# Degrees gathered by tile on TensorE, dense chunks written one at a time, and a three-tile first block in a graph-plus-FFN kernel

## The chip, the core and the metric

The kernel runs on one NeuronCore of a Trainium2 chip. The metric is the device time of one execution in microseconds: 1091.48 us, the median of three runs (1091.08 to 1091.6).

The engines are named as in the profile: PE is TensorE, DVE VectorE, ACT ScalarE, POOL GpSimd, SP SyncE. Each works through its own list of instructions in order and waits on semaphores. PSUM is the memory that PE writes; SBUF holds all else.

## The reference

The input `x` has 3125 rows of 256 numbers; 50000 weighted edges lead from node `src` to node `dst`, sorted by `dst`. Two graph layers are followed by a feed-forward network of eight experts:

```python
ew = jnp.clip(jnp.abs(_safe(edge_weight.reshape(-1))), 1e-06, None)
deg = jax.ops.segment_sum(ew, col, num_segments=N) + 1.0
dis = jax.lax.rsqrt(deg)
for W, b, g, be in ((W1, b1, ln_g1, ln_b1), (W2, b2, ln_g2, ln_b2)):
    h_res = h
    xw = h @ W
    msg = (dis[row] * ew * dis[col])[:, None] * xw[row]
    agg = jax.ops.segment_sum(msg, col, num_segments=N)
    h = agg + (dis * dis)[:, None] * xw + b
    h = relu(layernorm(h, g, be)) + h_res
...
w = softmax(mean(x, axis=0) @ Wr + br)           # eight gates per row
h = relu(bn(einsum('bfd,edh->bfeh', x, W1) + b1))
h = relu(bn(einsum('bfeh,ehk->bfek', h, W2) + b2))
y = einsum('bfeh,ehd->bfed', h, Wo) + bo
out = x1 + einsum('bfed,fe->bfd', y, w)
```

All inputs are float32, and the kernel works in float32: the FFN as three products of a high and a low part.

## The kernel before

**Tiles, groups, chunks.** The nodes make 25 tiles of 128 rows. The edges make 56 groups of 7 chunks of 128 edges (`G`, `C`). Both layers walk the 35 last groups from the end (`OG`), one step `i` for a group, 245 chunks in a layer: POOL fetches the 128 source rows of a chunk with an indirect DMA (L669) into one of the 14 slots of `ring`, DVE makes a weighted one-hot matrix of the targets (L1550), PE multiplies them into `psE` (L1035), and DVE adds a group's sum to `agg` (L1613). POOL may run at most 14 chunks ahead of PE, since a slot has to be used before it is filled again.

**The dense part.** The edges of the first four tiles (`DT`, 24 groups, 168 chunks) are not gathered. Each chunk becomes a matrix over source tile and target, which is added to the dense matrix `dense_A`: ACT builds the wide one-hot (`early_lo`, two instructions, L799 and L801), DVE the source one-hot (L1558), PE multiplies them (L1055) into one of two banks of `psY`, and DVE adds the bank to `dense_A` (L1580, "take"). The window of targets is `width` columns for each of 25 tiles. The 7 chunks of a group go in parts of 2, 2, 2 and 1 (`PARTS`), one bank and one take for a part; chunks of a part of two need the width of two chunks, between 3 and 20, the last chunk needs 3 to 12. PE waits for the take before the last one when a part begins. 7 or 8 dense chunks stand in each of the steps 0 to 21. Later `dense_A` is multiplied with the table of the first layer (`apply_first`, L1065) and of the second (`apply_second`, L1073, in `apply_early` and `apply_rest`).

**The setup.** PE turns the edge lists from rows into columns; DVE makes statistics of `x`, the one-hots for the degrees in four batches, and the smallest and largest target of groups and parts (`spans`). A matmul with `shift16` (L993) spreads the degree sums; DVE then selects by tile with `tsel`, an array of 25 x 56 (L1392, L1453, L1455), and gets `dis` from it. ACT and DVE scale the table by `dis`, SP stores it, and only then can POOL gather. `dense_A` lies over early buffers; ACT clears it in two halves (L745, L743), the second one after the table is scaled.

**The turn.** After the last gathered chunk of layer 1 the last block of tiles (4, 1 tile) is normalised and multiplied with the second weight matrix, its table rows are stored, and `apply_rest` multiplies `dense_A` with the tiles 3, 5, 6 (`LATE_TILES`) and 4 (`LAST_TILES`). The dense sums go to `agg`, and the first block of the second layer runs through layer norm and FFN.

**Layer 2 and FFN.** `B2` lists the blocks of tiles: (0, 2), (21, 4), (17, 4), (13, 4), (9, 4), (5, 4), (2, 3), first tile and count. A block runs through eight experts `e`: hidden layer 2 of expert `e`, hidden layer 1 of `e + 1`, then y. ACT applies the ReLU (L875) and makes the high part (L878), DVE the low part (L1828), PE multiplies (L1161) and DVE adds y to `acc` (L1902). Between them stand the gathered chunks of layer 2 and the layer norm of the next block, at fixed experts. The order is written out by hand, engine by engine.

## Time and profile before

| What | Value |
|---|---|
| median of the runs | 1091.48 us |
| the profiled execution: its time, its span | 1090.9 us, 1089.0 us |
| PE busy | 941.4 us, 86% |
| DVE busy | 784.1 us, 72% |
| ACT busy | 607.9 us, 56% |
| POOL busy | 535.6 us, 49% |
| DMA packets, mean rate | 106.15 MB, 97 GB/s |

The busy shares are means over stages with different limits; the span has a setup, layer 1 (from 98 us on), a turn at 445 us, and the FFN with layer 2. A matmul of float32 shows as two records. Where an engine stands idle, the profile names what ended the wait; idle time of an engine that nothing waits for costs nothing. Times are positions in the profiled execution.

### The profile page before, as it was taken

To read this page: it belongs to the slowest core of one execution; us is meant where nothing else is said; L and a number is where in the kernel's file an instruction comes from. 1 tells how busy PE (TensorE), PEld (TensorE's weight loads), DVE (VectorE), ACT (ScalarE), POOL (GpSimd) and SP (SyncE) were. 2 spreads that over 40 slices of the span, in tenths; PEclk is the share of its full clock that TensorE was granted. 3 is DMA by queue.
4 is the path that set the end of the run, shared out by engine and by line. 5 is a ranking of instruction groups with operands and counts; after the bars stand their busy time and mean duration, and the time that the engine had idled before them with its cause. 6 is when DMAs were issued, how large, how long until landed. Compare 5 with 4: busy or idle time off the path is not lost.

```text
span 1089.0 us, 16055 instructions
## 1 busy us (share of the span) xinstructions
PE 941.4 (86%) x5193; PEld 803.0 (74%) x5193; DVE 784.1 (72%) x2069; ACT 607.9 (56%) x1050; POOL 535.6 (49%) x567
## 2 busy tenths in 40 slices
PE   2951767799999899749689999999999999899897
PEld 1850646577777788547678888888888888787797
DVE  6886687866875886458667786787778687666554
ACT  3636887888991221152553646554554555566564
POOL 7502777777656777257625653565467632000000
PEclk9965999999999999969899999999999999999998
DMA  6208734443336474243222223223223411100000
GB/s 187 98 7 267 220 98 131 116 136 116 107 96 193 141 243 125 75 121 102 80 85 78 79 72 104 65 77 105 84 81 93 147 49 30 49 1 1 20 1 15
DMA packets 65424, 106.15 MB, mean 97 GB/s; under 512 B 10111, under 2 KB 49494, under 8 KB 65342
## 3 DMA queue, kind: packets, MB, share of 16 engines
q0 software_dynamic: 23520, 64.26, 20.4%
q1 hardware_dynamic: 41822, 40.87, 11.7%
q8 instruction: 44, 0.72, 0.3%
q14 instruction: 38, 0.31, 0.1%
HBM read 88.78 MB, written 16.31 MB: 96 GB/s over the span
## 4 chain that ended last, share of the span: by engine, by line
PE 57%; DVE 22%; ACT 8%; issue 5%; POOL 3%; DMA 3%; DVEq 0%; SPq 0%; ACTq 0%; POOLq 0%
PE psH L1161 18%; PE psE L1035 13%; PE psY L1161 8%; PE psY L1055 6%; PE psY L1073 4%; ACT hid L875 4%; PE psH L1065 3%; POOL ring L669 3%; DVE onehot L1550 2%; DMA ring<-table,srcs 2%; DVE hid_lo L1828 2%; ACT hid_hi L878 2%; PE psN L1115 2%; DVE acc L1902 2%; DVE stats L1622 1%
## 5 line engine op out<-in xcount | busy, mean ns | idle before, releaser
L669 POOL DMA_INDIRECT ring<-table,srcs x490 | 499.4, 1019 | 343.8 <-PE psE L1035 171.6
L1035 PE MATMUL psE<-ring,onehot 128*128 128x256 f32 x980 | 268.2, 389 | 46.1 <-DMA ring<-table,srcs 38.0
L875 ACT ACTIVATE hid<-psH,hid_b,hid_s 128x512 f32<-128x512 f32 (+2 forms) x224 | 162.7, 726 | 182.7 <-PE psH L1161 159.1
L1828 DVE TENSOR_TENSOR hid_lo<-hid,hid_hi 128x512 fp32r<-128x512 f32 (+2 forms) x224 | 140.2, 633 | 149.4 <-ACT hid_hi L878 149.1
L1035 PEld LDWEIGHTS psE<-ring,onehot 128*128 128x128 f32 x980 | 183.3, 193 | 81.1 <-issue 40.3
L1550 DVE TENSOR_SCALAR onehot<-iota,dm,ew 128x128 f32<-128x128 f32 x490 | 148.1, 353 | 1.7 <-issue 0.5
L1161 PE MATMUL psY<-w_hi,hid_hi 128*128 128x256 f32 x400 | 121.5, 304 | 20.4 <-DVE hid_lo L1828 20.4
L878 ACT ACTIVATE hid_hi<-hid 128x512 fp32r<-128x512 f32 (+2 forms) x224 | 131.2, 586 | 7.1
L1055 PE MATMUL psY<-early_lo,early_hi 128*128 128x100 f32 (+17 forms) x336 | 107.6, 409 | 17.3 <-DVE dense_A L1580 17.2
L1161 PE MATMUL psY<-w_hi,hid_lo 128*128 128x256 f32 x400 | 114.8, 287 | 0.0
L1161 PE MATMUL psY<-w_lo,hid_hi 128*128 128x256 f32 x400 | 114.8, 287 | 0.0
L801 ACT ACTIVATE early_lo<-early_lo,early_hi 128x100 f32<-128x100 f32 (+17 forms) x168 | 102.8, 612 | 5.6
L799 ACT ACTIVATE early_lo<-early_lo,early_hi 128x100 f32<-128x100 f32 (+17 forms) x168 | 85.7, 510 | 26.6 <-PE psY L1055 24.9
L1161 PEld LDWEIGHTS psY<-w_hi,hid_hi 128*128 128x128 f32 x400 | 77.8, 195 | 27.6 <-DVE hid_lo L1828 26.8
L1161 PE MATMUL psH<-hnT_hi,w_hi 128*128 128x512 f32 (+2 forms) x224 | 87.2, 389 | 4.9 <-ACT hid L875 4.9
L1055 PEld LDWEIGHTS psY<-early_lo,early_hi 128*128 128x128 f32 x336 | 64.9, 200 | 34.4 <-DVE dense_A L1580 24.2
L1161 PE MATMUL psH<-hid_hi,w_hi 128*128 128x512 f32 (+2 forms) x224 | 85.7, 383 | 3.6 <-DVE hid_lo L1828 3.6
L1902 DVE SCALAR_TENSOR_TENSOR acc<-psY,gate,acc 128x256 f32<-128x256 f32 x200 | 83.4, 476 | 7.2 <-PE psY L1161 5.9
L1161 PE MATMUL psH<-hnT_lo,w_hi 128*128 128x512 f32 (+2 forms) x224 | 84.8, 379 | 0.0
L1161 PE MATMUL psH<-hnT_hi,w_lo 128*128 128x512 f32 (+2 forms) x224 | 84.8, 379 | 0.0
L1161 PE MATMUL psH<-hid_hi,w_lo 128*128 128x512 f32 (+2 forms) x224 | 83.1, 371 | 0.0
L1161 PE MATMUL psH<-hid_lo,w_hi 128*128 128x512 f32 (+2 forms) x224 | 82.9, 370 | 0.0
(265 smaller groups left out, 1496.1 us busy)
## 6 DMA issues: line engine op xcount, KB each, us to landing
ring<-table,srcs POOLq DMA_INDIRECT x490, 2.8
early_lo<-in_L_ffn_W SPq DMA_DIRECT2D x16, 256.0 KB, 8.8
hn<-in_x SPq DMA_DIRECT2D x6, 512.0 KB, 8.9
normed<-hn SPq DMA_DIRECT2D x6, 512.0 KB, 3.0
table<-agg SPq DMA_DIRECT2D x6, 512.0 KB, 5.2
...
```

Source lines behind the costliest of these rows:

```text
L669: p.indirect_dma_start(ring[:, m % RING, :], None, table[layer], bass.IndirectOffsetOnAxis(ap=srcs[:, col:col + 1], axis=0)).then_inc(s_ga ...
L799: a.activation(oh, iota_d[:, 0:w], ACT.Abs, bias=nkey[:, g, cc:cc + 1]).then_inc(s_dense_abs, 1)
L801: a.activation(oh, oh, ACT.Relu, bias=ewd[:, g, cc:cc + 1], scale=newd[:, g, cc:cc + 1]).then_inc(s_dense_d, 1)
L875: a.activation(hid[:, m, 0:w], psH[:, m, 0:w], ACT.Relu, bias=hid_b[:, l, col:col + 1], scale=hid_s[:, l, col:col + 1]).then_inc(s_hid_fre ...
L878: a.activation(hid_hi[l][:, m, 0:w], hid[:, m, 0:w], ACT.Copy).then_inc(s_hid_hi, 1)
L1035: q.matmul(psE[:, m % 2, 0:D], onehot[:, mc % RING, :], ring[:, mc % RING, :], start=c == 0, stop=c == C - 1).then_inc(s_used, 1)
L1055: q.matmul(psY[:, p % 2, 0:w], one_hot_s[n % NS], one_hot_d[n % ND][:, 0:w], start=c == first, stop=c == first + count - 1).then_inc(s_den ...
L1073: return q.matmul(psY_f[:, t * D:(t + 1) * D], dense_A[:, j, t * T:(t + 1) * T], agg_t[:, j, :], start=j == EARLY_TILES[0] and t % 2 == 0, ...
L1161: last = q.matmul(ps, lhsT, rhs, start=start and i == 0, stop=stop and i == 2)
L1550: v.tensor_scalar(onehot[:, m % RING, :], iota[:, :], dm[:, col:col + 1], ew[:, col:col + 1], ALU.is_equal, ALU.mult).then_inc(s_oh, 1)
L1828: v.tensor_tensor(hid_lo[l][:, m, 0:w], hid[:, m, 0:w], hid_hi[l][:, m, 0:w].bitcast(F32), ALU.subtract).then_inc(s_hid_lo, 1)
L1902: last = v.scalar_tensor_tensor(acc[par][:, t, :], psY[:, u, (t % 2) * D:(t % 2 + 1) * D], gate[par][:, t, e:e + 1], acc[par][:, t, :], AL ...
```

## The change

It consists of edits in four places.

*Setup.* `shift16` and `tsel` go. The degree sums are transposed (eight small PE transposes), DVE splits each group's sums into those for its first tile and for the next (`deg_of`), and two matmuls with `to_tile` give the degrees by tile. `to_tile` and `first_node` are made in `spans`, which now takes the extremes of all 7 chunks instead of 4 parts. The statistics of the last nine tiles come before the edge work, the casts of the source indices go from DVE to ACT, eight instructions on the group masks go behind the scaling of the table, and ACT clears both halves of `dense_A` before `dis`.

*Dense part.* Each chunk is a part of its own: own bank, own take (168 instead of 96), the narrow width for all, 12 instead of 7 buffers for the wide one-hot.

*Turn.* `apply_rest` takes tiles 3 and 5 before the last transposes, tile 6 half before and half behind the last second-table matmul, and then tile 4. An `Exp` of one column stands behind the high part of `hnT`. Two pieces of low weights go before `hnT_low`.

*Blocks.* `B2` begins with (0, 3) and ends with (3, 2). In the first block the repair of bad values and the second norm stand half an expert later.

```diff
-PARTS = [(0, 2), (2, 2), (4, 2), (6, 1)]
-NPART = len(PARTS)
...
-WIDTH = [[width(g * ROW + (4 + 2 * a) * 128, (256, 128)[a]) for g in range(DG)] for a in range(2)]
-WIDTH_MAX = max(max(w) for w in WIDTH)
+WIDTH = [width(g * ROW + (C - 1) * 128, 128) for g in range(DG)]
+WIDTH_MAX = max(WIDTH)
 TILE_GROUPS = [ceil((mean + SIGMAS * dev) / ROW) for mean, dev in (edges_below(T * (t + 1)) for t in range(DT))]
-ND = C
+ND = 12
...
-B2 = [(0, 2), (21, 4), (17, 4), (13, 4), (9, 4), (5, 4), (2, 3)]
+B2 = [(0, 3), (21, 4), (17, 4), (13, 4), (9, 4), (5, 4), (3, 2)]
...
+            if p == 1:
+                act.wait_ge(s_src_in, 32)
+                a.activation(lsrc[:, ROW:2 * ROW], lsrc[:, 0:ROW].bitcast(I32), ACT.Copy).then_inc(s_early_act, 1)
+            if p == 2:
+                x_root(1, first_half, NT)
+            if p == 8:
+                act.wait_ge(s_cols, 3)
+                a.activation(in_groups(srcs), by_column(psY[:, 0, :]), ACT.Copy).then_inc(s_srcs, 1)
...
+        act.wait_ge(s_cols, 4)
+        act.wait_ge(s_A_clear, 5)
+        clear(half, NT * DN, half // 5)
+        act.sem_inc(s_early, 1)
...
+            a.activation(no_use[:, :], eps[:, 0:1], ACT.Exp).then_inc(s_table, 1)
...
+                if e == AT_RSTD + 1 and k == 0:
+                    norm(1, 1)
...
-            last = q.matmul(psY[:, 1, 320:320 + G], shift16[:, 112 - 16 * j:240 - 16 * j], deg1[:, :, j],
-                            start=j == 0, stop=j == 7)
+            last = q.transpose(psY[0:G, 1, 16 * j:16 * j + 16], deg1[:, :, j], ident[0:16, 0:16])
+        last.then_inc(s_cols, 1)
+        pe.wait_ge(s_deg_split, 1)
+        for h in range(2):
+            last = q.matmul(psY[:, 1, 320:320 + NT], deg_of[:, h, :], to_tile[:, h, :], start=h == 0, stop=h == 1)
...
-            k = part_of(c)
-            p = g * NPART + k
-            first, count = PARTS[k]
             if n == 0:
                 pe.wait_ge(s_dis, 1)
-            if c == first and p >= 2:
-                pe.wait_ge(s_dense_take, p - 1)
+            if n >= 2:
+                pe.wait_ge(s_dense_take, n - 1)
             pe.wait_ge(s_dense_d, n + 1)
             pe.wait_ge(s_dense_s, n + 1)
-            w = NT * part_width(g, k)
-            q.matmul(psY[:, p % 2, 0:w], one_hot_s[n % NS], one_hot_d[n % ND][:, 0:w], start=c == first,
-                     stop=c == first + count - 1).then_inc(s_dense_used, 1)
+            w = NT * WIDTH[n // C]
+            q.matmul(psY[:, n % 2, 0:w], one_hot_s[n % NS], one_hot_d[n % ND][:, 0:w], start=True,
+                     stop=True).then_inc(s_dense_used, 1)
...
-        def apply_rest(tiles):
+        def apply_rest(tiles, first=0, end=DT):
             for j in tiles:
-                for t in range(DT):
+                pe.wait_ge(s_own, 1 + [j in range(s, s + w) for s, w in B1].index(True))
+                for t in range(first, end):
                     last = apply_second(j, t)
             return last
...
-        pe.wait_ge(s_own, NB1 - 1)
         pe.wait_ge(s_take, OG)
-        apply_rest(LATE_TILES)
+        apply_rest(LATE_TILES[:-1])
         transpose_h(NB1 - 1)
+        apply_rest(LATE_TILES[-1:], 0, DT // 2)
         second_table(NB1 - 1)
-        pe.wait_ge(s_own, NB1)
+        apply_rest(LATE_TILES[-1:], DT // 2, DT)
         apply_rest(LAST_TILES).then_inc(s_apply, 1)
...
-            inside = ldst[:, 2 * ROW:3 * ROW]
-            pre(v.scalar_tensor_tensor(inside, dstf, NOWHERE - 1, dstf, ALU.is_lt, ALU.mult))
-            for i, (t, op) in enumerate(((dstf, ALU.min), (inside, ALU.max))):
-                o = i * NPART
-                pre(v.tensor_reduce(gext[:, o:o + 3], t[:, 0:6 * 128].rearrange("p (k n) -> p k n", k=3), AX.X, op))
-                pre(v.tensor_reduce(gext[:, o + 3:o + 4], t[:, 6 * 128:ROW], AX.X, op))
-                pre(v.tensor_reduce(gext[:, 2 * NPART + i:2 * NPART + i + 1], gext[:, o:o + NPART], AX.X, op))
-            dve.wait_ge(s_pool, 3)
+            for i, op in enumerate((ALU.min, ALU.max)):
+                o = i * C
+                if op == ALU.max:
+                    ends = dstf[:, REST // 128 * 128:ROW]
+                    pre(v.scalar_tensor_tensor(ends, ends, NOWHERE - 1, ends, ALU.is_lt, ALU.mult))
+                pre(v.tensor_reduce(gext[:, o:o + C], dstf.rearrange("p (k n) -> p k n", k=C), AX.X, op))
+                pre(v.tensor_reduce(gext[:, 2 * C + i:2 * C + i + 1], gext[:, o:o + C], AX.X, op))
+
+            for n, (op, mask) in enumerate(((ALU.bitwise_and, T - 1), (ALU.arith_shift_right, 7))):
+                pre(v.tensor_copy(first_int[:, 0:1], gext[:, 2 * C:2 * C + 1]))
+                pre(v.tensor_scalar(first_int[:, 1:2], first_int[:, 0:1], mask, None, op))
+                pre(v.tensor_copy(first_node[:, n:n + 1], first_int[:, 1:2]))
+            for n in range(2):
+                pre(v.tensor_scalar(to_tile[:, n, :], iota[0:G, 0:NT], float(n), first_node[:, 1:2], ALU.subtract,
+                                    ALU.is_equal))
...
         for b in range(4):
             x_stats(b)
+        dve.sem_inc(s_var_x, 1)
         x_rstd(0, 0, sum(n for _, n in XB[:4]))
+        for b in range(4, len(XB)):
+            x_stats(b)
+        dve.sem_inc(s_var_x, 1)
         destinations()
+        x_rstd(1, sum(n for _, n in XB[:4]), NT)
         weights()
         degree_onehots(0)
-        sources()
-        for b in range(4, len(XB)):
-            x_stats(b)
-        x_rstd(1, sum(n for _, n in XB[:4]), NT)
         degree_onehots(1)
-        tiles_and_sources()
+        tiles()
+        spans()
         degree_onehots(2)
-        spans()
         degree_onehots(3)
...
-        pre(v.tensor_copy(gint[:, 0, :], gmin))
-        pre(v.tensor_scalar(gint[:, 1, :], gint[:, 0, :], 127, None, ALU.bitwise_and))
-        pre(v.tensor_copy(r, gint[:, 1, :]))
-        pre(v.tensor_scalar(gint[:, 1, :], gint[:, 0, :], 7, None, ALU.arith_shift_right))
-        pre(v.tensor_copy(tile_g, gint[:, 1, :]))
-        pre(v.tensor_scalar(mask_hi[:, :], r, iota_p[:, :], None, ALU.is_gt))
-        pre(v.tensor_scalar(mask_lo[:, :], r, iota_p[:, :], None, ALU.is_le))
-        pre(v.tensor_tensor(tile_g, tile_g, mask_hi[:, :], ALU.add))
-
-        pre(v.tensor_tensor(tsel[:, :, :], tile_g.unsqueeze(1).broadcast_to([128, NT, G]),
-                            iota[:, 0:NT].unsqueeze(2).broadcast_to([128, NT, G]), ALU.is_equal))
...
+        dve.wait_ge(s_cols, 5)
+        for n, op in enumerate((ALU.is_ge, ALU.is_lt)):
+            last = v.scalar_tensor_tensor(deg_of[:, n, :], iota[0:G, :], first_node[:, 0:1], psY[0:G, 1, 0:T], op, ALU.mult)
+        last.then_inc(s_deg_split, 1)
...
-        pre(v.tensor_tensor(tsel[:, :, :], tsel[:, :, :],
-                            psY[:, 1, 320:320 + G].unsqueeze(1).broadcast_to([128, NT, G]), ALU.mult))
-        pre(v.tensor_reduce(deg[:, :], tsel[:, :, :], AX.X, ALU.add))
-        pre(v.scalar_tensor_tensor(deg[:, :], deg[:, :], flag[:, 1:2], degf[:, :], ALU.mult, ALU.add))
+        pre(v.scalar_tensor_tensor(deg[:, :], psY[:, 1, 320:320 + NT], flag[:, 1:2], degf[:, :], ALU.mult, ALU.add))
...
-                if n % C == sum(PARTS[k]) - 1:
-                    p, w = g * NPART + k, part_width(g, k)
-                    dve.wait_ge(s_dense_used, n + 1)
-                    if p == 0:
-                        dve.wait_ge(s_A_clear, A_CLEARS)
-                    else:
-                        dve.wait_ge(s_dense_take, p)
-                    part = dense_A[:, :, ds(bases[k][1], w)]
-                    v.tensor_tensor(part, part, psY[:, p % 2, 0:NT * w].rearrange("p (j d) -> p j d", d=w),
-                                    ALU.add).then_inc(s_dense_take, 1)
...
+                dve.wait_ge(s_dense_used, n + 1)
+                if n == 0:
+                    dve.wait_ge(s_A_clear, A_CLEARS)
+                else:
+                    dve.wait_ge(s_dense_take, n)
+                part = dense_A[:, :, ds(bases[k][1], w)]
+                v.tensor_tensor(part, part, psY[:, n % 2, 0:NT * w].rearrange("p (j d) -> p j d", d=w),
+                                ALU.add).then_inc(s_dense_take, 1)
...
+        low_weights(8)
+        low_weights(9)
         hnT_low(0)
         v.memset(acc[1][:, BT - 1, :], 0.0).then_inc(s_acc_clear, 1)
-        low_weights(8)
+        low_weights(10)
...
+                if k == 0 and e == conv_at(0) + 1:
+                    clear_bad(nn)
...
-                if k == 0 and e < 3:
-                    low_weights(9 + e)
+                if k == 0 and e == 0:
+                    low_weights(11)
...
-                    clean_conv(nn)
+                    find_bad(nn)
+                    if k > 0:
+                        clear_bad(nn)
```

The instructions of VectorE from the first use of the degrees to the scaling of the table (`agg<-agg,dis`), before:

```order
L1453 TENSOR_TENSOR tsel<-tsel,psY 128x1400
L1455 TENSOR_REDUCE deg<-tsel 128x25
L1456 SCALAR_TENSOR_TENSOR deg<-deg,flag,degf 128x25
L1264 RECIPROCAL dis<-dis 128x25
L1265 SCALAR_TENSOR_TENSOR newton<-deg,dis 128x25
L1266 SCALAR_TENSOR_TENSOR newton<-newton,dis 128x25
L1267 TENSOR_SCALAR newton<-newton 128x25
L1268 TENSOR_TENSOR dis<-dis,newton 128x25
L1464 TENSOR_TENSOR agg<-agg,dis 128x1024 x3
L1464 TENSOR_TENSOR agg<-agg,dis 128x256
L1468 TENSOR_TENSOR gnum<-gnum,low 128x56
L1469 CAST gint<-gnum 128x56
```

and of the same place after the change:

```order
L1441 SCALAR_TENSOR_TENSOR deg<-psY,flag,degf 128x25
L1257 RECIPROCAL dis<-dis 128x25
L1258 SCALAR_TENSOR_TENSOR newton<-deg,dis 128x25
L1259 SCALAR_TENSOR_TENSOR newton<-newton,dis 128x25
L1260 TENSOR_SCALAR newton<-newton 128x25
L1261 TENSOR_TENSOR dis<-dis,newton 128x25
L1449 TENSOR_TENSOR agg<-agg,dis 128x1024 x3
L1449 TENSOR_TENSOR agg<-agg,dis 128x256
L1453 CAST gint<-gnum 128x56
L1454 TENSOR_SCALAR gint<-gint 128x56
L1455 CAST gnum<-gint 128x56
L1456 TENSOR_SCALAR gint<-gint 128x56
```

The two instructions on `tsel` are gone, and instructions that stood earlier (`gint`) now follow the scaling.

VectorE in the dense part, beside the layer norm of a block (`hc`), while it adds to `dense_A`; `early_hi` is the source one-hot. Before:

```order
L1550 TENSOR_SCALAR onehot<-iota,dm,ew 128x128
L1558 TENSOR_SCALAR early_hi<-iota,early_hi 128x128 x2
L1677 SCALAR_TENSOR_TENSOR hc<-hc 128x1024
L1550 TENSOR_SCALAR onehot<-iota,dm,ew 128x128
L1558 TENSOR_SCALAR early_hi<-iota,early_hi 128x128
L1580 ISA
L1580 TENSOR_TENSOR dense_A<-dense_A,psY 128x25x12
L1683 SCALAR_TENSOR_TENSOR hc<-hc,h_res 128x1024
L1550 TENSOR_SCALAR onehot<-iota,dm,ew 128x128
L1558 TENSOR_SCALAR early_hi<-iota,early_hi 128x128
L1550 TENSOR_SCALAR onehot<-iota,dm,ew 128x128
L1558 TENSOR_SCALAR early_hi<-iota,early_hi 128x128
```

and at the same place after the change:

```order
L1660 SCALAR_TENSOR_TENSOR hc<-hc 128x1024
L1535 TENSOR_SCALAR onehot<-iota,dm,ew 128x128
L1543 TENSOR_SCALAR early_hi<-iota,early_hi 128x128
L1563 ISA
L1563 TENSOR_TENSOR dense_A<-dense_A,psY 128x25x8
L1666 SCALAR_TENSOR_TENSOR hc<-hc,h_res 128x1024
L1535 TENSOR_SCALAR onehot<-iota,dm,ew 128x128
L1543 TENSOR_SCALAR early_hi<-iota,early_hi 128x128
L1563 ISA
L1563 TENSOR_TENSOR dense_A<-dense_A,psY 128x25x8
L1535 TENSOR_SCALAR onehot<-iota,dm,ew 128x128
L1543 TENSOR_SCALAR early_hi<-iota,early_hi 128x128
```

Each source one-hot is now followed by a take of its own, of 25 x 8 columns instead of one of 25 x 12 for two.

TensorE at the turn: `psE` is the last gathered chunk, `psN` and `psH` take table and transposes of the last blocks, `psY` is the dense matrix times the table. Before:

```order
L1035 MATMUL psE<-ring,onehot 128x256
L1073 MATMUL psY<-agg,dense_A 128x256
L1035 MATMUL psE<-ring,onehot 128x256
L1073 MATMUL psY<-agg,dense_A 128x256 x2
L1115 MATMUL psN<-gW_sb,hT 128x256 x4
L1073 MATMUL psY<-agg,dense_A 128x256 x12
L1105 MATMUL psH<-ident,hc 128x128 x2
L1115 MATMUL psH<-gW_sb,hT 128x256 x2
L1073 MATMUL psY<-agg,dense_A 128x256 x4
```

and after the change:

```order
L1065 MATMUL psY<-agg,dense_A 128x256
L1031 MATMUL psE<-ring,onehot 128x256
L1065 MATMUL psY<-agg,dense_A 128x256 x2
L1108 MATMUL psN<-gW_sb,hT 128x256 x4
L1065 MATMUL psY<-agg,dense_A 128x256 x8
L1098 MATMUL psH<-ident,hc 128x128 x2
L1065 MATMUL psY<-agg,dense_A 128x256 x2
L1108 MATMUL psH<-gW_sb,hT 128x256 x2
L1065 MATMUL psY<-agg,dense_A 128x256 x6
```

Twelve matmuls stood as one piece before the transposes of the last block; eight do so now, and the other four are split round its table.

## Rows read from the trace of the kernel before

**Rows 1.** Stretches: busy us (x instructions) of PE, PEld, DVE, ACT, POOL; clock, DMA.
```profile
98.00:250.00 152.00, 116.32 (x507) 92.98 (x508) 111.25 (x373) 125.88 (x257) 117.06 (x114) 0.92 0.50 152
250.00:345.00 95.00, 93.98 (x372) 69.60 (x371) 69.26 (x204) 73.97 (x121) 58.52 (x59) 1.00 0.40 118
345.00:441.00 96.00, 93.16 (x443) 81.75 (x442) 69.41 (x188) 17.70 (x33) 73.12 (x74) 1.00 0.57 173
480.00:563.00 83.00, 68.60 (x410) 60.36 (x410) 59.33 (x164) 39.44 (x80) 47.00 (x46) 0.92 0.30 87
563.00:1000.00 437.00, 424.71 (x2337) 370.33 (x2336) 325.38 (x788) 244.55 (x370) 190.85 (x186) 0.99 0.25 73
```
**Rows 2.** Timeline of DVE in the setup: start, us, instruction, [idle before].
```profile
33.07 0.61 DVE L1298 CAST lsrc<-lsrc 56x896 f32<-56x896 int32 x1
...
41.51 0.21 DVE L1264 RECIPROCAL rstd<-rstd 128x9 f32<-128x9 f32 x1 [3.11 <-ACT rstd L689]
...
70.39 1.62 DVE L1392 TENSOR_TENSOR tsel<-gnum,iota 128x1400 f32<-128x1400 f32 x1
...
79.31 1.61 DVE L1453 TENSOR_TENSOR tsel<-tsel,psY 128x1400 f32<-128x1400 f32 x1 [1.68 <-issue]
80.96 1.61 DVE L1455 TENSOR_REDUCE deg<-tsel 128x25 f32<-128x1400 f32 x1
82.61 0.25 DVE L1456 SCALAR_TENSOR_TENSOR deg<-deg,flag,degf 128x25 f32<-128x25 f32 x1
```
**Rows 3.** Group: the last batch of degree matmuls on PE (busy, mean ns).
```profile
L976 PE MATMUL psY<-ohw,oh_b 128*16 128x24 bf16 x98 | 2.6, 178 | 1.9 <-DVE ohw L1357 1.9
```
**Rows 4.** Timeline of POOL: the first gather of layer 1 and of layer 2.
```profile
98.43 1.17 POOL L669 DMA_INDIRECT ring<-table,srcs  x1 [29.50 <-issue]
...
460.29 0.94 POOL L669 DMA_INDIRECT ring<-table,srcs  x1 [19.92 <-DMA table<-t2st]
```
**Rows 5.** Waits between 250 and 345 us: total, times, longest.
```profile
POOL ring L669 <- PE psE L1035: 22.8, 18, 3.3
```
**Rows 6.** Waits of PE between 98 and 250 us.
```profile
PE psY L1055 <- DVE dense_A L1580: 16.2, 12, 2.2
```
**Rows 7.** Timeline of PE at 297 us, two pieces that follow each other.
```profile
297.60 1.59 PE L1055 MATMUL psY<-early_lo,early_hi 128*128 128x425 f32 x4
299.03 0.59 PE L1065 MATMUL psH<-early_hi,dense_A 128*128 128x256 f32 x2
```
**Rows 8.** Groups by form: dense takes of DVE, two widths.
```profile
L1580 DVE TENSOR_TENSOR dense_A<-dense_A,psY 128x100 f32 x9 | 2.3, 256 | 2.4 <-PE psY L1055 2.4
L1580 DVE TENSOR_TENSOR dense_A<-dense_A,psY 128x500 f32 x3 | 2.0, 673 | 1.4 <-PE psY L1055 1.3
```
**Rows 9.** Chain of waits at the turn: start, us, what.
```profile
448.14 7.13 PE psY L1073 x24
...
460.09 0.70 DVE agg L1590
...
479.81 2.76 PE psH L1161 x12
```
**Rows 10.** Timeline of DVE: the same instruction for one tile and for two.
```profile
448.42 0.43 DVE L1669 TENSOR_TENSOR hc<-hc,gvec 128x256 f32<-128x256 f32 x1 [0.33 <-ACT hc L785]
...
466.86 0.69 DVE L1669 TENSOR_TENSOR hc<-hc,gvec 128x512 f32<-128x512 f32 x1 [1.16 <-ACT hc L785]
```
**Rows 11.** Timeline of ACT before the first exponentials.
```profile
480.71 1.28 ACT L862 ACT_TABLE_LOAD   x1 [3.56 <-DVE logit L1805]
```
**Rows 12.** Chain of waits in the last block: one round of an expert.
```profile
1058.30 4.36 PE psH L1161 x24
1062.66 2.23 PE psY L1161 x18
```
**Rows 13.** Groups by form: ACT's two parts of a hidden half, two tiles.
```profile
L875 ACT ACTIVATE hid<-psH,hid_b,hid_s 128x256 f32<-128x256 f32 x32 | 17.8, 555 | 30.4 <-PE psH L1161 23.3 <-DVE hid_lo L1828 6.8
L878 ACT ACTIVATE hid_hi<-hid 128x256 fp32r<-128x256 f32 x32 | 13.3, 417 | 1.0
```

142 lines of the change are left out of this document (62 added, 80 removed).

## The prediction

> **What bounds the kernel now.** I began with the stretches [rows 1], because the shares of the whole span mix stages with different limits. In each the reader is to see which engine has no room. From 98 to 250 us PE is busy 116.3 of 152 us, so nothing in the core's own arithmetic fills the time; from 250 to 345 PE is busy 93.98 of 95; from 345 to 441, when the dense part is over, 93.2 of 96, at one gather per 1.30 us (74 in 96). In the first block of the FFN (480 to 563) PE is busy 68.6 of 83, which leaves 14.4 us idle, and from 563 to 1000 it is busy 424.7 of 437: there nothing but PE's own work counts. Then I read what waits for what. The first gather starts at 98.43, after a long wait [rows 4], and POOL then issues its gathers until 440.4 (the first of layer 2 at 460.29 less 19.92 idle): 342 us for 245 gathers, where 1.30 us each would make 318. The missing time shows as POOL waiting for a slot that PE frees: 22.8 us in 18 waits between 250 and 345 [rows 5], of which 0.3 each is part of every issue, so 17.4 us of true stall. There PE is the bound and holds up the gathers. So layer 1 is: setup until the first gather, gathers, a PE-bound piece. The chain at the turn [rows 9] and in the last block [rows 12] gives the rest: both are latency, no full engine. The profiled execution has a span of 1089.0 us and a time of 1090.9, 1.9 around it; the median of the runs is 0.6 above. All sums are made against 1090.9.
>
> **Setup.** The chain runs through DVE. Removed from it: three passes over 1400 columns, 1.62 + 1.61 + 1.61 = 4.84 us; the wait of 3.11 us before the `rstd` of the last nine tiles, since the destinations now stand between the statistics and it; two casts of 0.61 that go to ACT, 1.2; eight small instructions on `gint` and masks that move behind the scaling, at 0.25 each (the price of the small one at 82.61) 2.0 [rows 2]. Together 11.1 us. Added: wider reductions in `spans` against fewer, +0.6 (estimate); eight small instructions for `first_node` and `to_tile`, 2.0; `deg_of`, two small ones, 0.5; and a wait. The last batch of degree matmuls takes PE 2.6 us [rows 3], and the instructions that lay beside it on DVE are gone; also eight transposes, the split and two matmuls go from engine to engine. It costs 0 if other work still covers it and 2.6 if nothing does; I take 1.7, as little cover is left. Sum of added 4.8; net **-6.3**. Bounds: if the 3.11 wait returns in another place, about -3; if the exposed wait is nothing and ACT's casts were late before, -9. The moved 2.0 us on DVE are hidden by the table's store and the landing of the first gather. The second clear of `dense_A` runs before `dis` on ACT, where ACT waits. The first gather should start near 92.1.
>
> **Dense part.** PE's time per column is 1.59 us for two matmuls of 425 columns, the next one starting 1.43 us after: 1.43 / 850 = 1.68 ns [rows 7]. Over the 24 groups the widths in the code sum to 272 for the parts of two and 178 for single chunks; six chunks of each group get narrower, 6 x 25 x 94 = 14,100 columns x 1.68 ns = 23.7 us less on PE. Where gathers pace, that is worth nothing. The last 11 groups, which fall in 250 to 345, have 9,900 of these columns: 16.6 us, and there PE is full and POOL stalled 17.4.
> On DVE the takes cost more. 100 columns take 0.256 us and 500 take 0.673 [rows 8]: 1.04 ns a column and 0.15 fixed. 72 more takes are 10.8 us, and the columns go from (3 x 272 + 178) x 25 = 24,850 to 7 x 178 x 25 = 31,150, 6.5 us: **+17.4 us on DVE**. Half of it falls in the late piece: 69.3 + 8.7 = 78 busy of some 83 us (95 less the saving). An engine busy to 94% with PE coupled to it at two banks (PE may now be one chunk ahead, not a part of two) won't give all of it. I take **-12**, about seven tenths of the 17.4, with bounds -17.4 (all stalls gone) and, for the other end, the rival D below.
> The Trainium skill, "VectorE: DVE Perf Modes", section "The TRN2 errata — SBUF-src ops pay a fixed extra latency per instruction", speaks against this edit: it puts 120 cycles at 0.96 GHz, 0.125 us, on each VectorE instruction that reads PSUM, and advises tiles of at least 512 elements, where this change goes from up to 500 to at most 300. The trace agrees on the fixed part (0.15). By the page's figure the 72 takes would cost 9.0 us instead of 10.8, an estimate that leaves the sum as it is; that its advice decides is rival A.
>
> **Turn.** The twelve matmuls of tiles 3, 5, 6 start at 448.14, when the rows of the block of 5 and 6 are there, and hold PE for 7.13 us; the last block's transposes stand behind them, and the dense sum starts at 460.09 [rows 9]. Now tile 3 starts at once, tile 5 when its rows are there, then the transposes, and tile 6 goes into the two gaps round the last table. The four matmuls of tile 3 (1.7 us at 256 x 1.68 ns each) leave the path, and the last tile's transposes come some 3.5 us earlier; four of tile 6's lie in gaps that were idle. I take **-5.1**: 460.1 becomes 455.0 in today's times. Bounds -2 (only tile 3 gains) to -7.1 (all twelve hidden). The first gather of layer 2 moves with it.
>
> **The first block has three tiles instead of two.** From 460.09 to 479.81 a chain runs through the layer norm with no cover. A third tile adds 0.26 us to each whole-block DVE instruction (0.69 for two, 0.43 for one [rows 10]), some 12 of them: 3.1; two normalisations of a tile on ACT at 0.555, and the high part, about 0.3 more (estimate from 0.417 for 256 columns) [rows 13], 1.4; on PE four more router matmuls and two transposes, six at 0.23, 1.4 (the twelve of `psH` took 2.76, 0.23 each [rows 9]); the per-tile statistics 0.8. Sum **+6.7**, bounds 4.5 and 9. The `Exp` put before it takes the table load of 1.28 us [rows 11] off the path: **-1.3** (0 if the hidden work waits elsewhere).
>
> **Inside the first block.** PE's price of a tile: a round of the last block (three tiles) holds 4.36 + 2.23 = 6.59 us [rows 12]; for two tiles the 24 + 12 matmuls at 0.12 (the 18 of y, of 256 columns, took 0.124 each) make 4.32. A tile is 2.27 x 8 = 18.1 us, and PE had 14.4 idle: no less than +3.7 if all idle time is filled. In the first three experts the tile comes on top, 6.6, less 2 of waits for gathers; in the other five DVE and ACT, now longer, add about 1.2 each, 6: together 10.9. Against this stand what leaves DVE in that block: low weights -1.2, the repair half an expert later -1.3, the norm -2.5. I take **+6**, bounds 3.7 and 14.
>
> **Last block, two tiles instead of three.** No gathers lie beside it. Before: 8 x 6.59 [rows 12]. After: PE 4.32; ACT four parts at 0.555 + 0.417 = 3.9 [rows 13], with DVE's low part behind each before PE goes on. I take 4.9 a round, 8 x (6.59 - 4.9) = **-13.5**; bounds 4.32 (-18.2) and, if latency stays as it is, 5.9 (-5.5). The middle blocks hold as many tiles as before and are full of PE: 0.
>
> **Sum.** -6.3 - 12 - 5.1 + 6.7 - 1.3 + 6 - 13.5 = -25.5; 1090.9 - 25.5 = 1065.4, and 0.6 for the median: **1066.0**. Its own range, with the bounds not all at one end, is 1056 to 1078.
>
> **Rivals.**
> A. *DVE holds the dense part.* The takes fill DVE and PE waits for them in place of its own columns; POOL's stall of 17.4 hardly shrinks, b is -3: 1075. For it: 94% busy DVE. Against: what ended the idle time before the takes was PE, not the other way round [rows 8].
> B. *All of it fits.* POOL's stalls vanish (-17.4) and the first block grows by no more than 3.7, with the last at 4.4: -5.4 - 2.3 - 4 = 11.7 under the forecast, 1054. For it: gathers at 1.30 us are shown in 345 to 441. Against: DVE as above.
> C. *The moved tile buys nothing.* The first block grows by what the last one loses, 13 to 14, instead of 6: 1074. For it: DVE (59.3) and ACT are no longer free beside gathers there; against: 14.4 us of idle PE.
> D. *Slower.* Every take now stands behind the wide instructions of the layer norm (1024 columns). Before, PE waited 12 times 1.35 us for a take between 98 and 250 [rows 6], while a part of two gave it two chunks of lead. If each of the 22 dense steps gets two more such waits, that is 44 x 1.35 = 59 us; PE's idle 36 us up to 250, of which 16 stay for present waits, take 20, the saving 16.6, and +23 is left instead of -12: 1101. It decides from 37 more waits on (20 + 16.6 + 13.5 = 50 us), where the time is that of before. Against: the one-hots and takes now alternate one for one on DVE, so a bank is emptied sooner after a wide instruction.
>
> **How the numbers follow.** Forecast 0.55, A 0.15, B 0.12, C 0.10, D 0.08. Differences under 0.2% (2 us) are what a measurement of this kernel can't tell from none. Of D most is slower, a small part about equal; a mix of A and C with the poor end of the turn is still 8 us faster. So faster 0.90, same 0.03, slower 0.07. The range: from 1051, a little under B, to 1082, past A and C; D lies outside, with the far end of B.
>
> **What would show it.** The first gather at 92 (89.5 to 95.5). POOL's waits for PE in the late dense piece under 8 us instead of 22.8, and gathers of layer 1 done in some 330 us instead of 342; DVE's busy time in the dense part 17 us higher. PE's waits for `dense_A` are the point to see: more than 50 us in all would be D, POOL still waiting 15 or more with DVE over 95% would be A. At the turn 12 us from the last own rows of 5 and 6 (448.1) to the dense add should become 7. From the dense add to the first hidden matmul 25 us instead of 19.7, without a table load. Eight rounds at 4.9 in the last block, and a first block of about 89 us; over 95 would be C. The forecast is wrong if PE idles in the dense part more than now, or if the first block grows by more than 14.

## The result, and the profile after

| | before | after |
|---|---|---|
| median of the runs | 1091.28 us | 1082.88 us (1081.45 to 1084.18) |
| ratio after / before | | 0.9933, 95% interval 0.9921 to 0.9944 |
| profiled execution: time, span | 1090.9, 1089.0 | 1083.1, 1081.3 |

The change makes the kernel 8 us faster. Forecast were 25 us and a time of 1066.0, with a range from 1051 to 1082: the time lies just outside. The first thing to read is a ledger of positions: the same events in both traces, each stretch between two of them. It adds up to the difference of the spans.

| stretch | before | after | change | forecast |
|---|---|---|---|---|
| start to first gather | 98.4 | 92.5 | -5.9 | -6.3 |
| first to last gather of layer 1 | 341.0 | 351.0 | **+10.0** | **-12** |
| last gather to dense sum | 20.7 | 16.4 | -4.3 | -5.1 |
| dense sum to first hidden matmul | 19.7 | 26.1 | +6.4 | +6.7 |
| first hidden matmul to first y of the second block | 99.1 | 103.3 | +4.2 | +6, -1.3 |
| to first y of the sixth block | 378.3 | 376.5 | -1.8 | 0 |
| to the last y | 125.1 | 110.3 | -14.8 | -13.5 |
| last y to the end | 6.8 | 5.2 | -1.6 | 0 |

One line is wrong, by 22 us, and with its sign. The others hold within 2 us. The stretches of the changed kernel (the same view and columns as [rows 1]):

```profile
98.00:250.00 152.00, 118.75 (x497) 91.86 (x498) 114.33 (x398) 103.36 (x235) 108.90 (x109) 0.83 0.47 143
250.00:345.00 95.00, 83.95 (x363) 67.51 (x363) 74.02 (x230) 60.97 (x120) 55.23 (x58) 0.98 0.35 105
345.00:441.00 96.00, 93.21 (x436) 81.48 (x435) 69.75 (x191) 17.48 (x33) 73.78 (x73) 0.98 0.59 182
480.00:563.00 83.00, 74.47 (x416) 68.60 (x416) 59.95 (x151) 40.72 (x72) 44.21 (x45) 0.93 0.28 84
```

From 250 to 345 PE is busy 83.95 of 95 us where it was 93.98: the PE time is indeed shorter, but POOL has not gone faster with it: 55.2 us busy, 58.5 before. PE idles, and still it is PE that POOL waits for. (That PE idles more in the dense part was the forecast's own sign of being wrong.) What POOL and PE wait for there (waits: total, times, longest; first PE from 98 to 250 as in [rows 6], then both from 250 to 345 as in [rows 5]):

```profile
PE psY L1047 <- DVE dense_A L1563: 28.6, 30, 2.2
```
```profile
POOL ring L653 <- PE psE L1031: 31.9, 23, 4.0
...
PE psY L1047 <- DVE dense_A L1563: 11.0, 12, 1.7
...
DVE dense_A L1563 <- issue: 4.8, 3, 1.7
```

PE's waits for takes rose from 17.2 us (13 times) to 39.6 (42 times), POOL's for PE in this stretch from 22.8 to 31.9. The cause of PE's waits is in VectorE's own row for the stretch from 92 to 345 us, changed kernel and then parts of two (the run `pairs` below):

```profile
DVE dense_A L1563 <- PE psY L1047: 31.0, 43, 3.7
DVE dense_A L1563 <- issue: 14.6, 10, 2.4
```
```profile
DVE dense_A L1594 <- PE psY L1067: 41.8, 42, 3.7
```

In the changed kernel VectorE also stands 14.6 us ahead of takes with no releaser ("issue"). One such place, VectorE and then PE (timelines; in brackets the idle time before):

```profile
137.78 0.25 DVE L1563 TENSOR_TENSOR dense_A<-dense_A,psY 128x100 f32 x1
139.68 0.28 DVE L1563 TENSOR_TENSOR dense_A<-dense_A,psY 128x125 f32 x1 [1.66 <-issue]
```
```profile
138.44 0.60 PE L1031 MATMUL psE<-ring,onehot 128*128 128x256 f32 x2
140.02 0.37 PE L1047 MATMUL psY<-early_lo,early_hi 128*128 128x125 f32 x1 [0.98 <-DVE dense_A L1563]
```

The width goes from 100 to 125 columns: this is the first chunk of a group, and ahead of its take stands the load of the group's window starts from SBUF into seven registers of VectorE. Before the change it was a load of four, one chunk ahead of the take that used it. The engine's timeline and its busy time leave these loads out, but the view of their line shows them (durations in ns: shortest, median, longest; then the first and the last start), in the kernel before and in the changed one:

```profile
L1569 DVEq TENSOR_LOAD <-early_lo x24: 339/343/625, 100.6 to 329.2; - x24
```
```profile
L1555 DVEq TENSOR_LOAD <-early_lo x24: 1034/1624/2681, 95.9 to 333.3; - x24
```

The load of this place takes 1.63 us from 137.63 on, while the take in front of it ends at 138.03; so some 1.2 us of the load are uncovered, and VectorE stands 1.66 us in all.

The other stretches. First gather of layer 1, last one, first of layer 2 (compare [rows 4]):

```profile
92.51 1.16 POOL L653 DMA_INDIRECT ring<-table,srcs  x1 [19.34 <-issue]
...
443.52 0.95 POOL L653 DMA_INDIRECT ring<-table,srcs  x1 [0.30 <-PE psE L1031]
462.07 1.02 POOL L653 DMA_INDIRECT ring<-table,srcs  x1 [17.61 <-DMA table<-t2st]
```

The `rstd` of the last nine tiles no longer waits (3.11 before, [rows 2]). A new wait of 1.88 us for the last degree matmuls stands ahead of the reduction; the 1.69 us ahead of `deg` take the place of the 1.68 ahead of `tsel` in [rows 2]:

```profile
29.89 0.22 DVE L1257 RECIPROCAL rstd<-rstd 128x9 f32<-128x9 f32 x1
...
67.65 1.26 DVE L1381 TENSOR_REDUCE deg<-psE 16x168 f32<-16x504 f32 x2 [1.88 <-PE psY L969]
...
76.27 0.24 DVE L1441 SCALAR_TENSOR_TENSOR deg<-psY,flag,degf 128x25 f32<-128x25 f32 x1 [1.69 <-PE psY L990]
```

At the turn the dense matmuls fill the gaps (PE, against the 7.13 us in one piece of [rows 9]), and the dense sum starts at once behind them:

```profile
454.80 0.44 PE L1098 MATMUL psH<-ident,hc 128*128 128x128 f32 x2
455.08 1.03 PE L1065 MATMUL psY<-agg,dense_A 128*128 128x256 f32 x4
455.94 1.03 PE L1108 MATMUL psH<-gW_sb,hT 128*128 128x256 f32 x4
456.81 3.05 PE L1065 MATMUL psY<-agg,dense_A 128*128 128x256 f32 x12
```
```profile
459.89 0.95 DVE L1573 TENSOR_TENSOR agg<-agg,psY 128x768 f32<-128x768 f32 x1 [2.09 <-PE psY L1065]
```

But the first gather of layer 2 gained only 2.3 us against the last of layer 1: the last table store landed later (transfers at the turn: size, time from issue to landing; before, then after):

```profile
table<-t2st SPq DMA_DIRECT2D x1, 128.0 KB, 1.7
```
```profile
table<-t2st SPq DMA_DIRECT2D x1, 128.0 KB, 3.7
```

The table load of ACT ([rows 11]) did not go away: it stands before the new `Exp` now, at 482.23, directly behind the high part of `hnT`, and no longer after a wait.

```profile
482.23 1.28 ACT L848 ACT_TABLE_LOAD   x1
```

The last block's rounds take 5.26 us where [rows 12] shows 6.59; they are now carried by ACT, four pieces of `hid` at 0.91 spacing (chain of waits, one round):

```profile
1051.65 0.99 PE psH L1154 x6
1052.66 0.57 ACT hid L866
1053.58 0.56 ACT hid L866
1054.49 0.56 ACT hid L866
1055.39 0.56 ACT hid L866
1056.42 0.44 DVE hid_lo L1811
1056.90 1.00 PE psH L1154 x6
```

### The profile page after: what moved, and what is told of

It is laid out like the page before. It is cut to its first block, busy times and chain, and to the rows that moved or that the text cites. A ratio compares the mean times of both kernels' runs of the same rounds, so it can differ in the third digit from the quotient of the medians.

```text
span 1081.3 us, 16247 instructions
## 1 busy us (share of the span) xinstructions
PE 930.2 (86%) x5189; PEld 797.4 (74%) x5189; DVE 793.1 (73%) x2142; ACT 584.8 (54%) x1059; POOL 527.8 (49%) x545
## 3 DMA queue, kind: packets, MB, share of 16 engines
q1 hardware_dynamic: 41822, 40.87, 11.7%
## 4 chain that ended last, share of the span: by engine, by line
PE 45%; DVE 30%; ACT 11%; issue 9%; DVEq 2%; DMA 2%; POOL 1%; SPq 0%; ACTq 0%; POOLq 0%
PE psH L1154 14%; PE psE L1031 11%; PE psY L1154 6%; ACT hid L866 6%; PE psY L1065 3%; DVE onehot L1535 3%; PE psY L1047 3%; PE psH L1057 3%; DVE hid_lo L1811 2%; ACT hid_hi L869 2%; DVE dense_A L1563 2%; DVE acc L1889 2%; DVE early_hi L1543 2%; PE psN L1108 2%; DVE agg L1596 2%
## 5 line engine op out<-in xcount | busy, mean ns | idle before, releaser
L1031 PE MATMUL psE<-ring,onehot 128*128 128x256 f32 x980 | 275.6, 398 | 29.7 <-DVE onehot L1535 24.5
L1031 PEld LDWEIGHTS psE<-ring,onehot 128*128 128x128 f32 x980 | 188.1, 199 | 53.8 <-DVE onehot L1535 25.9
L1047 PE MATMUL psY<-early_lo,early_hi 128*128 128x100 f32 (+9 forms) x336 | 95.9, 375 | 39.8 <-DVE dense_A L1563 39.6
L791 ACT ACTIVATE early_lo<-early_lo,early_hi 128x100 f32<-128x100 f32 (+9 forms) x168 | 91.0, 542 | 5.6
L1563 DVE TENSOR_TENSOR dense_A<-dense_A,psY 128x100 f32 (+9 forms) x168 | 57.7, 344 | 48.0 <-PE psY L1047 31.0
```

Of the source, the lines that this page charges most:

```text
L791: a.activation(oh, oh, ACT.Relu, bias=ewd[:, g, cc:cc + 1], scale=newd[:, g, cc:cc + 1]).then_inc(s_dense_d, 1)
L1031: q.matmul(psE[:, m % 2, 0:D], onehot[:, mc % RING, :], ring[:, mc % RING, :], start=c == 0, stop=c == C - 1).then_inc(s_used, 1)
L1047: q.matmul(psY[:, n % 2, 0:w], one_hot_s[n % NS], one_hot_d[n % ND][:, 0:w], start=True, stop=True).then_inc(s_dense_used, 1)
L1563: v.tensor_tensor(part, part, psY[:, n % 2, 0:NT * w].rearrange("p (j d) -> p j d", d=w), ALU.add).then_inc(s_dense_take, 1)
```

## The experiments

All times are medians of four or five executions (`b2_old`: ten), each beside the kernel before, whose own medians go from 1090.0 to 1091.3 in these groups: a difference of 1 us between runs of two groups says nothing. "Gathers" is the time from the first to the last gather of layer 1 in the profiled execution: 341.0 before, 351.0 after. It scatters by some 2 us, so the medians decide.

**Is it the dense part, and it alone?** `pairs` is the changed kernel with the dense part of before, `dense_only` the kernel before with the new dense part. Both put all lines of the dense part from one version into the other; the core is

```diff
-            if n >= 2:
-                pe.wait_ge(s_dense_take, n - 1)
+            if c == first and p >= 2:
+                pe.wait_ge(s_dense_take, p - 1)
-            w = NT * WIDTH[n // C]
+            w = NT * part_width(g, k)
```

pairs: 

> The changed kernel with the dense part of before: parts of 2, 2, 2 and 1 chunks, the widths of before, seven buffers; setup, turn and blocks stay changed. In the changed kernel layer 1's gathers take 351.0 us from the first to the last, before 341.0. If the dense part alone made that difference (both theories), it is 341 here and the time 1073. If the earlier start of the gathers, or the moved setup, made it, the gathers stay near 351 and the time near 1083.

dense_only: 

> The kernel before with only the dense part changed (each chunk its own part and take, narrow widths, twelve buffers). If the dense part costs 10 us by itself (both theories): gathers 351 and time 1101. If it costs only together with the earlier start of the gathers: 341 and 1091.

Measured: `pairs` 1072.52 us (gathers 339.8), ratio to before 0.9837, interval 0.981 to 0.9863; `dense_only` 1100.69 (gathers 349.4), 1.0098, interval 1.007 to 1.0125. Both as expected: the new dense part costs 10 us in either surrounding, and without it the change is worth 17 us and not 8. A version with two chunks side by side in each bank, four places in all, was planned and has no measured time.

**Banks or VectorE's time?** `three` gives the dense chunks a third bank; `more_dve` puts 72 VectorE instructions without use (16.1 us by its trace) into the parts-of-two version; `pairs3` is that version with the third bank.

```diff
-            if n >= 2:
-                pe.wait_ge(s_dense_take, n - 1)
+            lead = 3 if n < THREE else 2
+            if n >= lead:
+                pe.wait_ge(s_dense_take, n - lead + 1)
```
```diff
+                if n % C != sum(PARTS[k]) - 1:
+                    v.tensor_scalar(idle[:, :], iota[:, 0:88], 1.0, None, ALU.add).then_inc(s_idle, 1)
```

three: 

> The changed kernel with a third PSUM bank for the dense chunks (the second bank of psH, free until the dense matrix is multiplied for tile 2), for the first 138 of 168 chunks: the same matmuls and takes, PE may be three chunks ahead. In the changed kernel PE waited 42 times, 39.6 us, for takes, and gathers took 351.0. Theory 1, coupling through two banks with one chunk each: waits under 20 us, gathers 334 to 342, time 1065 to 1074. Theory 2, VectorE's added time sets the pace: gathers 348 to 352, time 1080 to 1084.

more_dve: 

> The parts-of-two version with 72 idle VectorE instructions more (88 columns, about 0.24 us each, 17 us in all, no output), one beside each dense chunk that has no take of its own: the added VectorE time of the change without its coupling. Theory 1: each only delays what stands behind it by 0.24 us; gathers 340 to 344, time 1072 to 1077. Theory 2, VectorE's time is the cause: gathers 348 to 352, time 1081 to 1084.

pairs3: 

> The changed setup, turn and blocks with the dense part of before in parts of two, and the third bank for the first 78 of 96 parts. With parts of two PE waited 11 times, 13.8 us, for takes, and ran full from 250 us on. Theory 1 says that a third bank takes most of the 13.8 us, but before 250 us gathers pace anyway: gathers 336 to 340 (339.8 without), time 1069 to 1073. Theory 2: no change at all, 1072.5.

Measured: `three` 1080.7 (gathers 347.3), PE's waits for takes 32.4 instead of 39.6 us. Gathers and waits lie between the two theories, the time at the lower end of theory 2: a third bank helps by 2.2 us, no more. `more_dve` 1073.18 (340.7): 16 us of VectorE time cost 0.7, inside the noise. The price that rival A put on the takes is not there. `pairs3` 1070.06 (336.4), waits for takes 13.8 to 6.1: as theory 1 had it.

**Do PE and VectorE meet too often?** `narrow_pairs` keeps the narrow matmuls and takes but lets two chunks share a bank, and VectorE takes both in a row; `narrow3` adds the third bank.

```diff
+            q, o = n // 2, n % 2 * 256
+            return psY[:, q % 2, o:o + w]
...
+                for u in ((n - 1, n) if n < IN_PAIRS else (n,)):
```

narrow_pairs: 

> The changed kernel, the same narrow matmuls and the same 168 narrow takes, but two chunks share a bank (columns 0 and 256) and VectorE takes both in a row when the second is done (140 of 168 chunks; the others are too wide and stay alone). PE meets a take once in two chunks, as before the change. Theory 1 (PE and VectorE meet too often with one chunk between; narrow columns themselves help, added VectorE time is harmless): PE's waits for takes under 22 us instead of 39.6, gathers 326 to 336 us, time 1060 to 1069. Rival: narrow matmuls bring nothing, since takes and VectorE decide however they are grouped: gathers 339 to 351, time 1072 to 1083.

narrow3: 

> As narrow_pairs, with a third bank for the first 66 pairs. A third bank gave the parts-of-two version 3.4 us of gathers and the changed kernel 3.7. Theory 1: 2 to 4 us less than narrow_pairs, 1057 to 1067, if PE still waits for takes there; nothing if gathers pace by then.

Measured: 1086.8 (353.9) and 1083.2 (351.0). Theory 1 fell here: with as few meetings as in the fast version it is slower than the change. PE waits 27 times for a take, but 41.8 us in all, up to 4.1 at a time. A third bank is worth 3.6 us here. What slow and fast versions did not share was found by adding up VectorE's idle time without releaser between 95 and 345 us: 16.1 us in the changed kernel, 16.2 in `dense_only`, 15.1 in `three`, 18.0 in `narrow_pairs`; 0.7 before, 0.5 in `pairs`, 0.7 in `more_dve`, 0.5 in `pairs3`. It stands where the window starts are loaded. That made theory 3.

**The register loads.** `early_load` moves the load of seven starts behind the take of the fifth chunk of the group before; `late_load` is the parts-of-two version with its load of four directly ahead of the take; the other two combine.

```diff
-                if k == 0:
-                    regs = [dve.alloc_register(f"base{g}_{m}") for m in range(C)]
-                    dve.load(regs, base_i[0:1, g * C:(g + 1) * C])
...
+                if k == C - 3 and g + 1 < DG:
+                    load_bases(g + 1)
```
```diff
-                if n % C == 0:
+                if n % C == 1:
                     regs = [dve.alloc_register(f"base{g}_{m}") for m in range(NPART)]
```

early_load: 

> The changed kernel with one edit: the load of the seven window starts of a group into registers stands behind the take of the fifth chunk of the group before, and no longer directly ahead of the take that uses it. Same takes, same matmuls, same banks. Theory 3, exposed register loads: VectorE's idle time without releaser falls from 16.1 us to under 3, gathers from 351.0 to 336 to 343, time 1066 to 1076. Rival, takes and banks as they are: gathers 347 to 352, time 1079 to 1084.

late_load: 

> The parts-of-two version (1072.5, gathers 339.8) with the load of the four starts of a group one chunk later, directly ahead of the take that uses it. Theory 3: idle time without releaser rises from 0.5 to 8 to 16 us and gathers take 343 to 351, time 1076 to 1084. Rival: no change, 1072.5.

three_early: 

> early_load and the third bank together. If the third bank's 3.7 us is of its own kind (waits behind wide VectorE instructions): 3 to 4 us less than early_load. If it only covered the register loads: the same as early_load.

narrow3_early: 

> The narrow chunks in pairs, three banks, and the loads early. 351.0 without them. Theory 3: the loads were what hid the worth of the narrow columns; gathers 328 to 336, time 1058 to 1068. If narrow columns are worth nothing: 339 to 343, 1070 to 1076.

Measured: `early_load` 1078.9 (345.7): 4 us of the 10, between the ranges of theory 3 and of its rival. Its trace shows why: the standing time has hardly shrunk (15.5 us in all, where under 3 were expected); it has moved with the load, most of it to the one-hot behind it.

```profile
DVE onehot L1535 <- PE psE L1031: 8.6, 7, 1.5
DVE onehot L1535 <- issue: 8.1, 8, 1.7
DVE agg L1603 <- issue: 4.1, 3, 1.7
DVE hc L1645 <- issue: 2.6, 2, 1.4
```

`late_load` 1073.66 (340.0): no effect, where theory 3 had 1076 to 1084. It says little on theory 3: its loads of four take 0.34 us each (8.6 us in all), not 1.62, and VectorE waits 43.0 us for PE ahead of its takes, so they have room. `three_early` 1074.18 (340.0): 4.7 less than `early_load`, so the third bank is of its own kind. `narrow3_early` 1077.83 (345.7), 5.4 less than `narrow3`, above its range too.

**How large a load?**

```diff
-                if k == C - 3 and g + 1 < DG:
-                    load_bases(g + 1)
+                if n + 1 < DCH:
+                    load_bases(n + 1, 1)
```

pairs7: 

> The parts-of-two version (1072.5, gathers 339.8) whose load of window starts reads seven values in place of four, three of them unused. If the number of values is what stops VectorE for 1.5 us: idle time ahead of the one-hot behind the load, 24 times up to 1.5 us, gathers 342 to 347, time 1074 to 1080. If only the place or what follows counts: no change, 1072.5.

split_three: 

> three_early (1074.2, gathers 340.0) with the load of seven split into four and three, behind the takes of the sixth and third chunk. If loads of seven have a price that loads of four don't: gathers 333 to 337, time 1067 to 1071, and the narrow columns begin to show. If a load costs the same whatever its size: two loads instead of one, gathers 341 to 346, time 1075 to 1080.

single_three: 

> three_early with a load of one start behind every take, for the next chunk: 168 loads of one in place of 24 of seven. If the price goes by the number of values (about 0.21 us each): the same sum, spread out, gathers 337 to 342. If it goes by the load: far slower, over 360 us of gathers and 1095. If small loads are free: 333 to 337, 1067 to 1071.

Measured: `pairs7` 1072.02 (341.5), `split_three` 1076.74 (346.7, its executions 1073 to 1081), `single_three` 1068.36 (335.7), ratio 0.98, interval 0.9784 to 0.9817: the fastest of all, with 168 loads instead of 24. The views of the lines that load, in this order, say what a load of each kind took:

```profile
L1584 DVEq TENSOR_LOAD <-early_lo x24: 1023/1033/1631, 95.5 to 322.2; - x24
L1560 DVEq TENSOR_LOAD <-early_lo x48: 346/766/1772, 95.8 to 333.4; - x48
L1560 DVEq TENSOR_LOAD <-early_lo x168: 296/303/1011, 95.8 to 327.4; - x168
```

Taken one by one, these loads follow a pattern. One value takes 0.30 us and each further one about 0.22: three take 0.74, four 0.96, seven 1.62. But four values whose first has a number that four divides take only 0.34 together, and seven from such a place 1.03. The parts-of-two version always loads four from such a place; the changed kernel loads seven from 0, 7, 14 and so on, and only every fourth of its loads starts well. That answers what the three times left open.

`pairs7` reads seven from the good places: its loads take 25.7 us instead of 8.6, and VectorE's idle time without releaser rises from 0.5 to 7.5 us, without any cost in time: its waits for PE ahead of takes fall by as much, from 41.8 to 34.6 us, so such stops only use up time in which it would have waited. `split_three` pays 0.96 and 0.75 for most groups where the one load of seven had taken 1.62; in sum its loads got longer (39.5 us, 35.5 in `three_early`), so it could gain nothing. In `single_three` the loads add up to still more, 54.6 us, but a single one is over in 0.30. The idle time without releaser ahead of one-hots is 3.4 us in 12 pieces, none over 0.7; with all others it is 7.1 us in 19, and the longest, 1.5, stands behind a load of seven for the gathered part that is no part of this edit:

```profile
DVE agg L1612 <- PE psE L1038: 15.9, 9, 4.6
DVE dense_A L1579 <- PE psY L1057: 14.4, 18, 3.8
DVE onehot L1545 <- issue: 3.4, 12, 0.7
```

Of the three expectations for it the third (small loads free, 1067 to 1071) is met in time and gathers. The loads are not free, they are short: the first expectation had their price about right, and left out that short loads mostly end while VectorE still has work in hand.

**The turn, the Exp, the tile.**

`turn_old` is `pairs` with `apply_rest(LATE_TILES)` in one piece as before; `store_first` and `no_exp` are `pairs` with

```diff
-        vectors(1)
         store_t2(NB1 - 1)
+        vectors(1)
```
```diff
-            a.activation(no_use[:, :], eps[:, 0:1], ACT.Exp).then_inc(s_table, 1)
```

and `b2_old` is the changed kernel with

```diff
-B2 = [(0, 3), (21, 4), (17, 4), (13, 4), (9, 4), (5, 4), (3, 2)]
+B2 = [(0, 2), (21, 4), (17, 4), (13, 4), (9, 4), (5, 4), (2, 3)]
```

turn_old: 

> The parts-of-two version with the order at the turn as before (tiles 3, 5, 6 in one piece before the last transposes, 4 after the table). The forecast of the change gave the new order 5.1 us; the traces show the last own rows to the dense sum 4.7 us shorter, but the first gather of layer 2 only 2.7 earlier, since the last table store landed in 3.7 us and not 1.7. If the dense sum sets the start of the FFN: 1077. If the first gathers of layer 2 do: 1075.

store_first: 

> The parts-of-two version with the last table store queued on SP ahead of the three loads of layer norm vectors instead of behind them. In the changed kernel this store landed in 3.7 us, before in 1.7, and the first gather of layer 2 gained only 2.7 of the 4.7 us of the turn. If the loads in front of it cost the 2 us: the gap from last to first gather falls from 19.2 to about 17.3 us. But the vectors then come some 2 us later than the dense sum needs them, so time 1071 to 1075; 1072.5 without the edit.

no_exp: 

> The parts-of-two version without the Exp of one column ahead of the first block. The forecast gave it 1.3 us; if the table load is on the path, 1073.8, if ACT has idle time there, 1072.5.

b2_old: 

> The changed kernel with the blocks of before: two tiles first, three last. By the positions in the two traces the third tile cost 6.4 us in the first chain and 4.2 in the first block, and gave back 14.8 in the last block and 3.4 beside it: net gain 7.6, so 1090 here. If the gain is the turn's and not the tile's: 1083. Forecast before the run of the change: 0.8 net, 1084.

Measured: `turn_old` 1078.48, 6.0 more than `pairs` (forecast 5.1), and 1.5 above the higher of the two expectations. By position the dense sum comes 3.0 us later behind the last gather than in `pairs` (19.9 us, 16.9) and the first gather of layer 2 0.9 us (20.2, 19.2): the turn is right in sign and near its size, and of the two it is the dense sum that decides. `store_first` 1075.68, just above its range: the gap from last to first gather is 17.1 instead of 19.2 us, so the three loads ahead of the store did cost 2 us, but the time is 3.2 worse, since layer norm now waits for its vectors (4.22 us behind the dense sum, where it had waited 0.30 in `pairs`). `no_exp` 1073.2: 0.7 more than `pairs`, not to be told from none. `b2_old` 1085.43: the third tile is worth 2.5 us, not 7.6. My expectation had charged the tile only what remained in the first block after the other edits had made that shorter. With the old blocks the last gather to the second block's first y takes 131.5 us (145.8 with three tiles, 139.5 before), and from there to the end 510.2 (492.0): 14.2 lost, where I had counted 10.6, and 18.2 won, as I had counted. Net 4.0 in these two executions, 2.5 in the medians.

## Why the prediction was wrong

**Setup, -6.3: right.** -5.9. The exposed wait for the last degree batch, taken as 1.7, shows as 1.88 ahead of the reduction.

**Dense part, -12: wrong, +10.** VectorE's added time, +17.4, was counted rightly: its takes went from 40.5 to 57.7 us. Three steps of the term failed, one after the other:

- "PE's time ... 23.7 us less". PE's busy time on dense matmuls fell by 11.7 (107.6 to 95.9). Between 98 and 250 us the granted clock, which goes between two levels of 1.2 and 2.4 GHz, was 0.83 of full speed where it had been 0.92, while PE's waits for takes there went from 12 to 30. Of the records of dense matmuls 19 began at the lower level before and 66 after; against the median of their width at the upper level they took 3.5 and 12.5 us longer. By this estimate the clock is up to 9 of the missing 12 us, less what such records overlap. The step counted columns at the price of one row at 297 us, with the clock at the upper level.
- "I take -12, about seven tenths". The seven tenths were a discount for VectorE's load, 94% by count. VectorE was never full (74.0 of 95 us), and `more_dve` shows that 16 us more of it cost nothing in the parts-of-two version. What costs is where a take comes late: PE is at most one chunk ahead of a take, and such a delay passes on to PE, then to the ring, then to POOL.
- The register loads were not priced at all. The order of the changed kernel had them in plain sight, a load directly ahead of the first take of each group. I counted only what the profile counts as busy; there a load shows as idle time with no releaser, and only the view of its line has its duration. By that view the loads take 37.1 us after the change and 8.5 before: 28.6 us more on VectorE, beside the 17.4 that were counted.

Moving the loads gives back 4.0 us (`early_load`), the third bank then 4.7 (`three_early`), loads of one another 5.8 (`single_three`). That is 14.5 together, more than the 10; the third bank is worth 2.5 to the fast version too (`pairs3`). Rival D, 59 us of waits behind wide instructions and slower as a whole, had the right engine pair and the right sign for the dense part, at too high a price: 29 waits more and not 44, 22 us and not 59. Its own 37 waits as the point of decision were not reached, and the whole stayed faster. Rival A had the saving hidden for a wrong reason, VectorE's work. Weighed with it was the Trainium skill, "VectorE: DVE Perf Modes", section "The TRN2 errata — SBUF-src ops pay a fixed extra latency per instruction", with a fixed cost of 120 cycles for an instruction that reads PSUM and its advice against small tiles. The trace agrees with a fixed cost of that kind: the takes, 185 columns in the mean, last 344 ns where those of the kernel before, 259 in the mean, lasted 422, which makes about 0.15 us fixed (the page's 120 cycles at 0.96 GHz are 0.125). But the advice did not decide: the best version with 168 small takes is as fast as the best one with 96.

A rival that no run separates is the clock. While the gathers of layer 1 go on it is at the lower level for 22 us in the kernel before and 31 in `pairs`, for 64 in the changed kernel and 43 in `single_three`. It does not put the versions in order (`narrow3` has 54 us of it and gathers of 351.0, `three_early` 49 and 340.0), but some part of the 10 us may be its.

**Are narrow columns worth anything?** With the best surroundings found for each, singles (1068.36) and parts of two (1070.06) differ by 1.7 us; against their own runs of the kernel before both are at 0.98, and their intervals overlap. The 16.6 us of late PE columns, on which the term rested, have not turned up in any version. In `single_three` PE still waits 28.6 us for takes, in `pairs3` 6.1. That this is what eats them is likely and not shown; a version with narrow columns and no such waits was not found.

**Turn, -5.1: right** (-4.3 in the ledger; by `turn_old` 6.0 in the medians and 3.0 by position), but the forecast that "the first gather of layer 2 moves with it" holds by half, because of the store. **Three tiles first: right as a sum.** The chain was +6.7 and measured +6.4. The block was +6 less 1.3 and measured +4.2; `b2_old` splits this into 9.0 for the tile (10.9 forecast) and -4.7 for the other edits in that block (-5.0 and -1.3 forecast). The `Exp` measured 0.7, inside the noise. The terms given for the tile, 6.6 less 2 and 6, make 10.6 and not 10.9, which changes nothing. **Last block, -13.5: the number right, -14.8, in part by luck.** A round takes 5.26 us and not 4.9, and eight of these make 10.6. From the last block's first y on the gain is 9.2 us; the other 5.5 lies in the sixth block, ahead of the short last block and beside a shorter layer norm, which the forecast did not name.

The sum of the forecast without the dense term is -13.5. Measured: -17.7 in the ledger, -17.4 by `pairs` against its own runs of the kernel before.
